# Finishing the output rows inside the expert stage: the gated residual and the gate travel with each sorted row

**Trace summary.** How to read it: one execution, slowest core, us unless ns; L and a number is a source line. 1 busy time by engine, 2 the same in 40 slices (tenths; PEclk the granted TensorE clock), 3 DMA queues, 4 the chain that set the end, 5 groups by cost and what they waited for, 6 DMA issues and landing times.

```text
span 1371.0 us, 34018 instructions
## 1 busy us (share of the span) xinstructions
PE 1076.1 (78%) x9664; PEld 770.8 (56%) x9664; DVE 969.5 (71%) x2464; ACT 642.8 (47%) x1553; POOL 658.1 (48%) x1056
## 2 busy tenths in 40 slices
PE   3778888888875378888888888888888873999950
PEld 1456455454644246565566656666566552999950
DVE  2858788777874478887887877887887733555547
ACT  2433444545341236566565656656556551444420
POOL 0522222122222547677677777777676553344420
PEclk9889999999997589999999999999999995999985
DMA  7100000000000354434434434434443401221138
GB/s 215 37 5 5 8 4 8 4 8 4 4 8 4 74 113 105 94 90 101 93 91 95 102 85 92 104 89 92 99 96 87 82 11 30 56 57 54 57 89 245
DMA packets 112770, 92.43 MB, mean 67 GB/s; under 512 B 12739, under 2 KB 104547, under 8 KB 109318
## 3 DMA queue, kind: packets, MB, share of 16 engines
q1 hardware_dynamic: 108358, 82.75, 25.6%
q0 software_dynamic: 4352, 8.96, 2.0%
HBM read 51.44 MB, written 39.44 MB: 66 GB/s over the span
## 4 chain that ended last, share of the span: by engine, by line
PE 18%; issue 14%; POOL 12%; DVE 8%; DMA 7%; ACT 6%; SPq 1%; POOLq 1%; ACTq 1%; DVEq 0%
PE PS L1745 5%; PE PS L1732 5%; ACT pexp L1138 4%; DMA qs<-negmax_dram 3%; POOL rt L1058 3%; POOL rows_dram L1105 2%; POOL pexp L1036 2%; PE PS L1742 1%; DVE nm L1278 1%; ACT parts L1150 1%; PE PS L1534 1%; DMA rt<-rowmod_dram 1%; DMA o_sb<-y_dram 1%; PE PS L1557 1%; PE PS L1521 1%
## 5 line engine op out<-in xcount | busy, mean ns | idle before, releaser
L1278 DVE TENSOR_REDUCE nm<-PS 128x2 f32<-128x512 f32 (+1 forms) x384 | 255.6, 684 | 76.5 <-PE PS L1574 43.4
L1138 ACT ACTIVATE pexp<-PS 128x512 f32<-128x512 f32 x384 | 214.0, 592 | 115.5 <-PE PS L1534 71.6
L1036 POOL TENSOR_SCALAR_AFFINE_SELECT pexp<-pexp 128x512 f32<-128x512 f32 x256 | 164.0, 641 | 111.3 <-ACT pexp L1138 110.4
L1121 POOL DMA_INDIRECT y_dram<-rt,to x68 | 66.7, 980 | 103.4 <-ACT rt L1237 80.5
L1557 PE MATMUL PS<-pexp,v 128*32 128x256 f32 (+1 forms) x2048 | 110.4, 333 | 1.3 <-ACT o_sb L1144 0.9
L1582 PE MATMUL PS<-ks,qs 128*128 128x256 bf16 x512 | 99.4, 277 | 0.0
L1534 PE MATMUL PS<-qs,ks 128*128 128x256 bf16 x512 | 83.0, 278 | 12.3 <-DMA qs<-negmax_dram 11.0
L1577 PE MATMUL PS<-above_sb,ident_b 128*128 128x256 bf16 x256 | 71.7, 280 | 23.8 <-DVE nm L1278 20.7
L221 POOL TENSOR_SCALAR ln_ve<-ln_mv 128x4 f32<-128x4 f32 x16 | 3.7, 230 | 168.5 <-DVE ln_mv L367 168.5
L564 PE MATMUL PS<-qg_bd,kg 128*128 128x512 f32 x128 | 59.1, 604 | 26.9 <-DVE sg L429 25.1
L1557 PEld LDWEIGHTS PS<-pexp,v 128*32 128x32 f32 x2048 | 53.8, 109 | 45.3 <-issue 19.2
(11 more groups left out here) (235 smaller groups left out, 2901.4 us busy)
## 6 DMA issues: line engine op xcount, KB each, us to landing
parts_dram<-parts SPq DMA_DIRECT2D x64, 192.0 KB, 2.1
qs<-parts_dram SPq DMA_DIRECT2D x32, 384.0 KB
ks<-parts_dram SPq DMA_DIRECT2D x32, 384.0 KB
parts_dram<-parts SPq DMA_DIRECT2D x64, 128.0 KB, 1.8
pexp<-rows_dram SPq DMA_DIRECT2D x68, 64.5 KB, 1.8
mod_bc<-rowmod_dram SPq DMA_DIRECT2D x32, 128.0 KB
parts_dram<-parts SPq DMA_DIRECT2D x64, 64.0 KB, 1.5
o_sb<-y_dram SPq DMA_DIRECT2D x16, 256.0 KB, 3.8
```

Of the source, the lines that this page charges most:

```text
L1036: pool.affine_select(out=buf, in_=buf, compare_op=ALU.is_ge, fill=0.0, base=0, pattern=[[0, 4], [1, P]], channel_multiplier=-1).then_inc(S ...
L1121: pool.indirect_dma_start(y_dram[:, :], bass.IndirectOffsetOnAxis(to[n.c % 4][:, 0:1], 0), ys[n.c % 4][:, :], None).then_inc(y_out[n.c % 4 ...
L1138: act.activation(pexp[:, hg % 2, x * 512:(x + 1) * 512], PS[:, PB[g % 2], :], ACT.Exp, scale=float(MD) ** -0.5).then_inc(S["prob_ready"], 1)
L1278: dve.tensor_reduce(to, PS[:, XB[g % 2], :].rearrange("p (h k) -> p h k", h=heads), AX.X, ALU.max, negate=True)\
```

**Timings so far.**

| | us |
|---|---|
| median of 3 runs | 1374.25 (1372.28 to 1376.09) |
| profiled execution, its time / its span | 1373.22 / 1371.0 |

**Computes.**

```python
x = L0_attn_x                                   # (32, 256, 128), float32
mod = (silu(c) @ wmod).reshape(32, 6, 1, 128)   # one row of 128 per batch for each of six parts
sa, ca, ga, sb, cb, gb = (mod[:, n] for n in range(6))
h = layernorm(x) * (1 + ca) + sa
x = x + ga * linear_attention(h)                # 4 heads, chunks of 64
h = layernorm(x) * (1 + cb) + sb
x = x + gb * ffn(h)

def ffn(r):
    r = r + mla_attention(rmsnorm(r, norm1_w))      # 16 heads of 8, latent 64, causal
    a = rmsnorm(r, norm2_w)
    top = argmax(a @ gate_w.T + gate_b)             # one of 4 experts for each of 8192 tokens
    y = relu(a @ W1[top].T + b1[top]) @ W2[top].T + b2[top]    # 128 -> 512 -> 128
    return r + y
```

**Change tried.** A sorted row grows from 129 to 385 floats: normalised row, token number, `r * gate + x` of the token, and the gate. In the batch loop SyncE loads the gate of each batch into the row buffer, and GpSimd forms `r_res * gate + x_res` beside it. In the expert stage SyncE loads the first 129 floats of a tile ahead as before, and the other 256 later in a transfer of their own; VectorE, in place of ScalarE, takes the result out of PSUM, multiplies it by the gate and adds the rest, and GpSimd scatters the finished row into the output itself; rows of padding have numbers past the end and are dropped. The output pass and `y_dram` are gone. VectorE loads the expert's number once a tile and copies the weights of both layers and one joined bias (512 + 128 columns) in the same turn; the places for the second layer's weights and for the biases are four instead of two.

```diff
-OUT_TURNS = (-2, 2, B // 2 - 2, B // 2, B // 2, 2, 2)
+ROW = 3 * D + 1
+RES, GB = D + 1, 2 * D + 1
...
-        a2 = [sb(f"a2_{n}", [P, TB, D + 1]) for n in range(3)]
+        a2 = [sb(f"a2_{n}", [P, TB, ROW]) for n in range(3)]
...
-        w2_now = [o_sb[:, 2 * n:2 * n + 2, :].rearrange("p a (b d) -> p (a b) d", d=D) for n in range(2)]
-        b1_now = [parts[0:96, n, :, :].rearrange("p x t -> p (x t)") for n in range(2)]
-        b2_now = [parts[0:96, 2, n, 0:D] for n in range(2)]
+        w2_now = [ks[0][:, 4 * n:4 * n + 4, :].rearrange("p h t -> p (h t)").bitcast(F32).rearrange("p (b d) -> p b d", d=D)
+                  for n in range(4)]
+        b_now = [ks[1][0:96, 3 * n:3 * n + 3, :].rearrange("p h t -> p (h t)")[:, 0:HID + D] for n in range(4)]
+        b1_now, b2_now = [x[:, 0:HID] for x in b_now], [x[:, HID:HID + D] for x in b_now]
...
-        ys = [rt2[:, n // 2, n % 2 * D:(n % 2 + 1) * D] for n in range(4)]
+        rest = [free[1][:, n * 2 * D:(n + 1) * 2 * D] for n in range(4)]
+        prod = [free[2][:, n * D:(n + 1) * D] for n in range(4)]
+        ys = [free[2][:, (4 + n) * D:(5 + n) * D] for n in range(4)]
...
-        rows_dram = nc.dram_tensor("rows_dram", (NE * REGION + NE * P, D + 1), F32, kind="Internal").ap()
-        y_dram = nc.dram_tensor("y_dram", (B * T + 2 * NE * P, D), F32, kind="Internal").ap()
+        rows_dram = nc.dram_tensor("rows_dram", (NE * REGION + NE * P, ROW), F32, kind="Internal").ap()
+        out_rows = out.rearrange("b t d -> (b t) d")
...
-        LOAD, ROWS, HIDDEN, SECOND, OUTPUT, BACK = 3, 1, 0, -1, -2, -2
+        LOAD, ROWS, HIDDEN, REST, OUTPUT, BACK = 3, 1, 0, 0, -2, -2
...
+                if on_(LATE):
+                    s = i + LATE
+                    if not isinstance(s.n, int) or s.n > 2:
+                        sp.wait_ge(rows_out, 16 * TB * (s.n + -2))
+                    sp.dma_start(a2[s.par][:, :, GB:ROW], rowmod_dram[bass.ds(s.n, 1), 3:4, :].broadcast_to([P, TB, D]))\
+                      .then_inc(gb_in[s.par], 16)
...
-                    sp.dma_start(xs[n.c % 4][:, :], rows_dram[bass.ds(at_row, P), :]).then_inc(tile_in[n.c % 4], 16)
+                    sp.dma_start(xs[n.c % 4][:, :], rows_dram[bass.ds(at_row, P), 0:D + 1]).then_inc(tile_in[n.c % 4], 16)
+                if on_(REST):
+                    n = i + REST
+                    rest_row = row(table[0:1, 0, bass.ds(n.n, 1)], mybir.EngineType.SP, NE * REGION + (NE - 1) * P)
+                    wait(sp, "ys_ready", n + -4)
+                    sp.dma_start(rest[n.c % 4], rows_dram[bass.ds(rest_row, P), RES:ROW]).then_inc(rest_in[n.c % 4], 16)
...
-            def out_body(i, on_):
-                if on_(GATHER):
-                    s = i + GATHER
-                    wait(sp, "fin1_ready", s + -2)
-                    sp.dma_start(gat[s.par].rearrange("p b t d -> p (b t) d"),
-                                 y_dram[bass.ds(s.n * 2 * T, 2 * T), :].rearrange("(t p) d -> p t d", p=P))\
-                      .then_inc(gat_in[s.par], 16)
...
-                if on_(0):
-                    wait(sp, "res_ready", i)
-                    sp.dma_start(out[bass.ds(i.n * 2, 2)].rearrange("b (t p) d -> p (b t) d", p=P),
-                                 res[i.par].rearrange("p b t d -> p (b t) d")).then_inc(res_out[i.par], 16)
...
+                    if j == 3 and on_(TAIL):
+                        s = i + TAIL
+                        pool.wait_ge(gb_in[s.par], 16 * (s.uses + 1))
+                        wait(pool, "r_ready", s)
+                        if not isinstance(s.n, int) or s.n > 2:
+                            pool.wait_ge(rows_out, 16 * TB * (s.n + -2))
+                        pool.tensor_tensor(a2[s.par][:, :, RES:GB], r_res[:, bass.ts(s.n, TB), :], a2[s.par][:, :, GB:ROW],
+                                           ALU.mult).then_inc(S["gated_ready"], 1)
+                        wait(pool, "gated_ready", s)
+                        pool.tensor_tensor(a2[s.par][:, :, RES:GB], a2[s.par][:, :, RES:GB], x_res[:, bass.ts(s.n, TB), :],
+                                           ALU.add).then_inc(S["rest_ready"], 1)
...
-                    pool.indirect_dma_start(y_dram[:, :], bass.IndirectOffsetOnAxis(to[n.c % 4][:, 0:1], 0),
-                                            ys[n.c % 4][:, :], None).then_inc(y_out[n.c % 4], 16)
+                    pool.indirect_dma_start(out_rows, bass.IndirectOffsetOnAxis(to[n.c % 4][:, 0:1], 0), ys[n.c % 4], None,
+                                            bounds_check=B * T - 1, oob_is_err=False).then_inc(y_out[n.c % 4], 16)
...
-                if on_(BACK):
-                    n = i + BACK
-                    wait(act, "y_mm", n)
-                    if not isinstance(n.n, int) or n.n >= 4:
-                        act.wait_ge(y_out[n.c % 4], 16 * (n.k + n.c // 4))
-                    act.activation(ys[n.c % 4][:, :], PS[:, YB[n.par], 0:D], ACT.Copy).then_inc(S["ys_ready"], 1)
...
-                    dve.tensor_copy(b1_now[n.par][:, :], bias3[:, bass.ds(e_hid * HID, HID)]).then_inc(S["hidden_set"], 1)
+                    wait(dve, "y_mm", n + -4)
+                    dve.tensor_copy(b_now[n.c % 4], bias3[:, bass.ds(e_hid * (HID + D), HID + D)]).then_inc(S["hidden_set"], 1)
+                    dve.tensor_copy(w2_now[n.c % 4], w2[:, bass.ds(e_hid * HT, HT), :]).then_inc(S["output_set"], 1)
...
-                if on_(SECOND):
-                    n = i + SECOND
-                    e_out = row(table[0:1, 1, bass.ds(n.n, 1)], mybir.EngineType.DVE, NE - 1)
-                    wait(dve, "y_mm", n + -2)
-                    dve.tensor_copy(w2_now[n.par][:, :, :], w2[:, bass.ds(e_out * HT, HT), :]).then_inc(S["output_set"], 1)
-                    dve.tensor_copy(b2_now[n.par][:, :], bias3[:, bass.ds(e_out * D + NE * HID, D)])\
-                       .then_inc(S["output_set"], 1)
+                if on_(BACK):
+                    n = i + BACK
+                    wait(dve, "y_mm", n)
+                    dve.wait_ge(rest_in[n.c % 4], 16 * (n.k + n.c // 4 + 1))
+                    dve.tensor_tensor(prod[n.c % 4], PS[:, YB[n.par], 0:D], rest[n.c % 4][:, D:2 * D], ALU.mult)\
+                       .then_inc(S["prod_ready"], 1)
+                    if not isinstance(n.n, int) or n.n >= 4:
+                        dve.wait_ge(y_out[n.c % 4], 16 * (n.k + n.c // 4))
+                    wait(dve, "prod_ready", n)
+                    dve.tensor_tensor(ys[n.c % 4], prod[n.c % 4], rest[n.c % 4][:, 0:D], ALU.add)\
+                       .then_inc(S["ys_ready"], 1)
...
-            turns(dve, out_body, *OUT_TURNS)
...
-                    wait(pe, "ys_ready", n + -2)
+                    wait(pe, "prod_ready", n + -2)
```

More of the change, by code:

```diff
@@ L680, in feed_forward_constants @@
     ones = sb("ones_sb", [P, P], BF16)
-    filler = sb("filler", [P, D + 2 * NE])
+    filler = sb("filler", [P, ROW - 1 + 2 * NE])
     token = sb("token", [P, B * TB])
@@ L812, in feed_forward @@
         pad_at = sb("pad_at", [P, NE], U32)
-        past = sb("past", [P, NE, B * TB])
         tiles_of = sb("tiles_of", [P, NE])
         tile0 = sb("tile0", [P, NE])
[L816 to L819, removed]
+        free = [qs[n][:, :, :].rearrange("p h t -> p (h t)").bitcast(F32) for n in range(3)]
+        past = free[0][:, 0:NE * B * TB].rearrange("p (e t) -> p e t", e=NE)
+        region_of = free[0][:, 256:256 + SORTED_TILES * NE].rearrange("p (n e) -> p n e", e=NE)
+        tiles_before = free[0][:, 528:528 + SORTED_TILES * NE].rearrange("p (n e) -> p n e", e=NE)
+        tile_f = free[0][:, 800:800 + 5 * SORTED_TILES].rearrange("p (f n) -> p f n", f=5)
+        table = free[0][:, 1152:1152 + 2 * SORTED_TILES].bitcast(I32).rearrange("p (f n) -> p f n", f=2)
         w1_now = [pexp[:, 0, n * HID:(n + 1) * HID] for n in range(2)]
-        w2_now = [o_sb[:, 2 * n:2 * n + 2, :].rearrange("p a (b d) -> p (a b) d", d=D) for n in range(2)]
-        b1_now = [parts[0:96, n, :, :].rearrange("p x t -> p (x t)") for n in range(2)]
-        b2_now = [parts[0:96, 2, n, 0:D] for n in range(2)]
+        w2_now = [ks[0][:, 4 * n:4 * n + 4, :].rearrange("p h t -> p (h t)").bitcast(F32).rearrange("p (b d) -> p b d", d=D)
+                  for n in range(4)]
+        b_now = [ks[1][0:96, 3 * n:3 * n + 3, :].rearrange("p h t -> p (h t)")[:, 0:HID + D] for n in range(4)]
+        b1_now, b2_now = [x[:, 0:HID] for x in b_now], [x[:, HID:HID + D] for x in b_now]
         hidT = [pexp[:, 1, n * HID:(n + 1) * HID].rearrange("p (m t) -> p m t", m=HT) for n in range(2)]
@@ L851, in feed_forward @@
         mod_in = sem("mod_in")
-        gb_in = [sem("gb_in0"), sem("gb_in1")]
+        gb_in = [sem(f"gb_in{n}") for n in range(3)]
+        rest_in = [sem(f"rest_in{n}") for n in range(4)]
         rows_out = sem("rows_out")
@@ L861, in feed_forward @@
         y_out = [sem(f"y_out{n}") for n in range(4)]
-        gat_in = [sem("gat_in0"), sem("gat_in1")]
         parts_out = [sem(f"parts_out{n}") for n in range(2)]
```

(40 more changed lines are left out.)

**Predicted.** Batch loop, experts and output pass run in sequence, with GpSimd often on the batch loop's chain and TensorE pacing the experts: 1374.3 - 45 (output pass) + 3 (experts) + 16 (GpSimd) + 1 (wide scatters) = 1349 us, between 1331 and 1370.

**Effect.**

| | before | changed |
|---|---|---|
| median, us | 1373.73 (1372.28 to 1376.09, 5 runs) | 1381.22 (1380.52 to 1384.53, 5 runs) |
| profiled execution, its time / its span | 1373.22 / 1371.0 | 1384.53 / 1382.8 |

A forecast was written before the change was run, and what follows sets the result against it.

The forecast's parts named there:

- The output pass was 45 us on the path, and goes: End of kernel: the output pass alone fills the last 45.1 us of the span; removing it is worth nearly 45 us.
- the last scatter would end the kernel soon after it lands: End of kernel: the last tile's scatter ends it, behind two DVE operations instead of one ACT copy, about 0.3 us later.
- GpSimd's 1.47 us a batch would be passed on by a third: Batch loop: two new GpSimd operations, 736 ns each; a third passed on, 0.5 us a batch, 16 us over 32 batches.
- 1 us more for wide rows: End of the batch loop: scatters three times as wide add perhaps 1 us.
- the 58.7 us: Batch loop: GpSimd's wait for ACT before its selects, over 16 batches, 3.7 us a batch; new work stands just before one.
- The wide scatter and the gate load would hardly matter: Batch loop: scatters three times as wide add perhaps 1 us at its end; no cost is given for the gate load.
- The expert stage would stay at TensorE's pace: Expert stage: TensorE sets the pace at 2.34 us a tile, with DVE just under it at 2.1 to 2.2 us.
- 3 us for jitter: Expert stage: allowance of 3 us because DVE's time a tile comes just under TensorE's.
- The account of VectorE: Expert stage: 1.34 us a tile busy, some 0.6 us added, 230 ns at issue: 2.1 to 2.2 us a tile.
- The other side: Whole kernel: all GpSimd time on the chain (47 us), DVE overtaking TensorE (7 us), about 1384 us; chance of slower 0.08.

**Why the prediction was wrong.**

The changed kernel takes 1381.2 us against 1373.7, 0.5% more; the forecast was 1349 us, within 1331 to 1370, and faster. The main cause of the outcome is the pair of operations on GpSimd that forms `r * gate + x` for each batch: with them alone left out the kernel took 1351.2 us, 30 us less than with them, and the batch loop had its old length (702.9 us, before 702.2, with them 732.6). They stand in slot 3, ahead of a select and of the reciprocal root that VectorE waits for. The second cause is SyncE's queue in the expert stage, 8 to 12 of the 16 us by which this stage grew. The two stages together take back more than the 40 us that the output pass gave.

- **The output pass was 45 us on the path, and goes.** Right in kind, 3 to 5 us too large. In the profile the stretch behind the last result shrank from 48.7 to 9.1 us, by 39.6, and the old kernel without its output pass gained 41.6 us. The step that was off is the forecast that the last scatter would end the kernel soon after it lands, about 3.6 us behind the last result in the kernel before. A kernel that ends with GpSimd's scatter has 8.4 to 9.6 us there, as the DRAIN that closes GpSimd's queue takes 7.3 to 8.0 us; in the kernel before, the output pass ran on beside it and hid it.
- **GpSimd's 1.47 us a batch would be passed on by a third, 16 us, with 1 us more for wide rows.** This step failed. The batch loop grew by 30.4 us, 0.95 us a batch, two thirds of the added time. The operations themselves measured 0.64 and 0.68 us with a gap of 0.17, as costed. The mistake was to take the 58.7 us for which GpSimd waits ahead of its selects as slack wherever it lies. The wait directly behind the new work was 0.31 us in the turn at 884 us; the long one, 1.19 us for ScalarE's exponential, comes behind the root, in slot 5, and stayed open at 1.18 us. Over the whole kernel VectorE's wait for the root grew from 23.9 to 51.7 us. Moved to just before the long wait, the operations cost 11 us and not 30, and the kernel took 1362.0 us. Nor is the cost even from turn to turn: of three turns of the steady loop two take 20.9 to 21.0 us, against some 20.3 before, and the third takes 21.4 to 21.6, or 22.9 when TensorE's clock falls in it. The size of 30 us is known to some 6 us only: the same loop code took 732.6 us here and 737.7 to 738.4 in three kernels changed only behind it.
- **The wide scatter and the gate load would hardly matter.** Right: with both kept and the two operations left out, the loop carried 112 GB/s against 92 and took 0.7 us more.
- **The expert stage would stay at TensorE's pace, 2.34 us a tile, with 3 us for jitter.** This step failed too: 165.3 us became 181.4. The account of VectorE was sound: it was busy for 36.7 us of 60, and with SyncE relieved 3.7 us of the 16.1 stayed, of which 3.4 us were waits for VectorE's bias copy. SyncE was left out of the sum. It reads two table values into registers a tile and issues two loads, 2.66 us a tile in the steady part, more than TensorE needs. With the address of the second load taken from the loop counter in place of a register read, the stage took 169.0 us; with the second load issued by ScalarE, 173.6 us. The read takes 0.61 us in the trace, from 1271.44 us to 1272.05. The Trainium skill, "DMA: Bandwidth & Descriptors", section on latency and other measured facts, gives about 600 ns as the floor of a `tensor_load`; if the register read is counted as one, the trace agrees.
- **The other side.** The strongest way to a slower kernel was given as 1384 us, by all of GpSimd's new time landing on the chain (47 us) and VectorE overtaking TensorE (7 us). The time came out within 3 us of it, which is luck: GpSimd's part was 30 us, and VectorE did not set the pace of the tiles; SyncE's queue, which no part of the prediction names, did.

**What to carry to other kernels.**

Idle time of an engine in the middle of a software pipeline is slack only for work placed directly ahead of the wait that makes it; find the slot of that wait in the timeline and put the new work there, and not ahead of something that another engine waits for. When a load is split in two, count the queue that issues it like any engine: here a register read is 0.6 us, an issue 0.33 us and the moves and gaps around them some 0.4 us, and two of each are 2.66 us, more than a tile of 2.34 us. Before a pass is counted as gained, look at what closes the kernel without it: here a DRAIN of 7.4 us on GpSimd that the pass had hidden.

**What the runs showed of the hardware that was not expected.**

In a slightly looser loop TensorE's clock fell more often. Stretches of the changed kernel (columns: stretch and length, then PE, PEld, DVE, ACT, POOL busy with counts, granted clock, DMA share, GB/s):

```profile
730.00:735.00 5.00, 4.34 (x50) 2.85 (x49) 3.92 (x11) 2.36 (x10) 4.35 (x9) 1.00 0.89 156
735.00:740.00 5.00, 3.41 (x30) 2.06 (x19) 3.50 (x7) 3.47 (x10) 3.31 (x7) 0.87 0.49 98
740.00:745.00 5.00, 3.93 (x36) 2.90 (x34) 3.42 (x9) 2.26 (x5) 3.78 (x9) 0.78 0.34 118
745.00:750.00 5.00, 4.71 (x57) 3.38 (x58) 3.45 (x13) 2.52 (x7) 2.87 (x5) 1.00 0.13 39
```

TensorE did 50, then 30 operations in 5 us, and the granted clock fell from the full 2.4 GHz to 1.2 GHz for part of two stretches. Not each such dip ends in a fall; three turns earlier the clock stayed up:

```profile
670.00:675.00 5.00, 3.34 (x34) 1.97 (x35) 3.59 (x8) 2.22 (x7) 3.34 (x8) 1.00 0.70 113
```

The turns with a fall took 22.9 to 23.0 us, turns at the same place in the loop without one 21.4 to 21.6, so a fall costs 1.3 to 1.6 us here. Between 560 and 1060 us the changed kernel has such falls around 740, 805, 870 and 935 us; the kernel before has one, the kernel with the two operations moved has one, and the kernel without them none. Some 5 to 6 us of the 30 are therefore the clock's, an estimate from these turns. When the falls set in differs from kernel to kernel even in the same code: with the second load on ScalarE the clock falls already in the turn that begins at 663 us, which took 22.9 us, and in every third turn from there on; in the changed kernel the same turn took 21.6 us, and the first to fall begins at 729 us. This is most of why batch loops of the same instructions took 732.6 to 738.4 us. The Trainium skill, "TensorE: Matmul & The Clock Gate", section on the HAM clock gate, says that "the default state is throttled, and activity releases the throttle"; by that rule, the drop in activity comes first, and in these rows it does.

The new place of GpSimd's two operations has a price elsewhere: VectorE's scaling of the rows, 497 ns in the mean in the changed kernel, took 682 ns with the operations moved, where they run beside it. Whether the two engines hinder each other there was not tried.
